# All values of a block in one step of a software pipeline, with the context's two multiplications on two engines

**Profile.** One profiled execution on the slowest core, in us unless ns is written; L12 is line 12 of the kernel. 1 busy time (PEld: TensorE's weight loads), 2 busy tenths in 40 slices (PEclk: granted clock), 3 DMA queues, 4 the chain that ended last, 5 costly groups with the idle time before them and its releaser, 6 DMA issues.

```text
span 534.7 us, 9197 instructions
## 1 busy us (share of the span) xinstructions
PE 457.3 (86%) x3314; PEld 362.9 (68%) x3314; DVE 392.7 (73%) x704; ACT 306.5 (57%) x471; POOL 183.5 (34%) x193
## 2 busy tenths in 40 slices
PE   4778989898989897641189999999999999999993
PEld 3443454454545453331089999999999999999993
DVE  3755788897978788758457787777867788777761
ACT  3436547464646543301367776887768777687760
POOL 6590242627354644416002313124131243212411
PEclk9979999999989999866589999999999999999997
DMA  6463030121220202111686766777578775776400
GB/s 179 124 212 109 2 98 1 53 87 57 83 91 1 79 2 80 40 39 70 203 310 222 248 201 213 262 247 246 178 230 273 230 232 182 245 258 223 130 21 21
DMA packets 56334, 77.30 MB, mean 145 GB/s; under 512 B 9163, under 2 KB 47180, under 8 KB 56289
## 3 DMA queue, kind: packets, MB, share of 16 engines
q1 hardware_dynamic: 52272, 65.51, 38.3%
q0 software_dynamic: 4016, 11.20, 6.0%
HBM read 65.50 MB, written 11.77 MB: 145 GB/s over the span
## 4 chain that ended last, share of the span: by engine, by line
PE 43%; DMA 2%; DVE 2%; ACT 2%; issue 1%; SPq 1%; POOL 0%; POOLq 0%
PE O L1403 19%; PE S L1390 15%; PE T L1390 8%; DMA g<-bins 2%; DVE h_l L1328 1%; PE X L1376 1%; ACT h_h L1288 1%; ACT h_f L1284 1%; DVE w_l L1310 0%; POOL out L1253 0%; DVE xe L1323 0%; SPq L284 0%; SPq L1227 0%; SPq L283 0%; DVE o L1342 0%
## 5 line engine op out<-in xcount | busy, mean ns | idle before, releaser
L1253 POOL DMA_INDIRECT out<-o,o_idx x39 | 64.8, 1662 | 210.3 <-DVE o L1342 174.3
L1403 PE MATMUL O<-w_h,h_h 128*128 128x256 f32 x312 | 91.8, 294 | 2.7 <-DVE h_l L1328 2.3
L1403 PE MATMUL O<-w_h,h_l 128*128 128x256 f32 x312 | 88.2, 283 | 0.0
L1403 PE MATMUL O<-w_l,h_h 128*128 128x256 f32 x312 | 88.2, 283 | 0.0
L1390 PE MATMUL S<-xeT_h,w_h 128*128 128x256 f32 (+1 forms) x240 | 67.8, 283 | 2.1 <-DVE xeT_l L1333 2.1
L1390 PE MATMUL S<-xeT_l,w_h 128*128 128x256 f32 (+1 forms) x240 | 68.1, 284 | 0.0
L1390 PE MATMUL S<-xeT_h,w_l 128*128 128x256 f32 (+1 forms) x240 | 68.0, 283 | 0.0
L1328 DVE TENSOR_TENSOR h_l<-h_f,h_h 128x512 fp32r<-128x512 f32 x78 | 51.9, 689 | 21.5 <-ACT h_h L1288 21.5
L1315 DVE TENSOR_TENSOR w_l<-w_raw,w_h 128x2048 fp32r<-128x2048 f32 x23 | 52.7, 2290 | 16.1 <-ACT w_h L1275 16.1
L1403 PEld LDWEIGHTS O<-w_h,h_h 128*128 128x128 f32 x312 | 59.4, 190 | 5.3 <-DVE h_l L1328 2.9
L1403 PEld LDWEIGHTS O<-w_l,h_h 128*128 128x128 f32 x312 | 59.6, 191 | 0.0
(11 more groups left out here) (193 smaller groups left out, 1030.3 us busy)
## 6 DMA issues: line engine op xcount, KB each, us to landing
w_raw<-W SPq DMA_DIRECT2D x46, 1024.0 KB, 7.0
g<-bins SPq DMA_DIRECT2D x16, 260.0 KB, 2.8
xt<-x SPq DMA_DIRECT2D x8, 512.0 KB, 4.8
pay<-x SPq DMA_DIRECT2D x8, 512.0 KB, 3.5
bins<-padding POOLq DMA_DIRECT2D x2, 1170.0 KB, 8.2
mi<-mask SPq DMA_DIRECT2D x8, 128.0 KB, 4.9
miT<-maskT SPq DMA_DIRECT2D x8, 128.0 KB, 2.7
g<-bins SPq DMA_DIRECT2D x7, 130.0 KB, 2.1
```

The source lines that it names most:

```text
L1253: pool.indirect_dma_start(out=out_rows, out_offset=bass.IndirectOffsetOnAxis(ap=o_idx[b.h][:, t:t + 1], axis=0), in_=o_sb[b.h][:, t, :], i ...
L1403: mm = pe.matmul(O[t][:, 0:H], hh[b.h][:, f, z], ww[b.h][:, f, :], start=(f == 0 and n == 0), stop=(f == FC - 1 and n == 2))
```

**Timings so far.**

- time, median of 3 runs: 535.43 us (534.21 to 535.65)
- profiled execution, its own time: 536.53 us
- its span: 534.7 us
- PE busy: 457.3 us (86%)
- DVE (VectorE) busy: 392.7 us (73%)
- ACT (ScalarE) busy: 306.5 us (57%)
- POOL (GpSimd) busy: 183.5 us (34%)
- 16 reciprocals of 128x512 on DVE: 53.5 us, 3342 ns each
- 16 multiplications `ctxn<-cn,rden` on DVE: 692 ns each, median (691 to 1390)
- from z (L785) to the one-hot's end (L810) in the step of the rows below: 4.0 us

**Task.**

```python
x = x + tanh(g_xattn[0]) * xattn(layernorm(x), ctx, ctx, mask)   # x: (4, 1024, 256), ctx: (4, 64, 256)
x = x + tanh(g_ffn[0]) * ffn(layernorm(x))

# xattn: 16 heads of 16 columns, 64 keys in each of 4 batches
scores = einsum('bhqd,bhkd->bhqk', qh, kh) / sqrt(16)
scores = where(mask == 0, -1e9, scores)
ctx = einsum('bhqk,bhkd->bhqd', softmax(scores), vh)
return concat(ctx) @ Wo.T + bo
# ffn: 8 experts, 256 -> 1024 -> 256
route = sigmoid(x @ Wr + br)
out = sum over e of (argmax(route) == e) * (gelu(x @ W1[e]) @ W2[e])
return out * max(route)
```

**Patch.** All values of a block are computed in its step `b`. TensorE issues the second group's values after the third token score of the step, and ScalarE's copies follow there. Four instead of eight buffers hold the exponentials. VectorE takes both reciprocals at the step's end, into two buffers, and multiplies only the second half; POOL multiplies the first half. The key scores of the first group start with banks 2 and 3, ahead of the wait for the X banks. The turned logits go to `O[0]` instead of `SC[0]`, so that the wait for the routing's one-hot moves from the projection to the first group's values.

```diff
-        NPB = 8
+        NPB = 4
-        rden = sb("rden", [P, BLK], f32, A)
+        rden = [sb(f"rden{i}", [P, BLK], f32, A) for i in range(HC)]
...
@@ POOL @@
+                def first_context(b):
+                    pool.wait_ge(s["chain_ctx"], HC * b.k + 1)
+                    pool.wait_ge(s["den_ready"], 4 * b.k + 2)
+                    wait(pool, s["wo_done"], T * b.k)
+                    pool.tensor_tensor(ctxn[:, 0, :], cn[:, 0, :], rden[0][:], ALU.mult).then_inc(s["ctx_done0"], 1)
...
                         scatter(d)
+                    if b is not None:
+                        first_context(b)
...
@@ ScalarE, step @@
                         route_exp(d)
-                    if c is not None and b is not None:
-                        sums(c, 1)
...
                         x1_copy(c)
-                    if b is not None and a is None:
+                    if b is not None:
                         sums(b, 1)
...
@@ VectorE, context(b, c) @@
-                    wait(dve, s["ctx_done"], 2 * b.k + c)
-                    cch.link(dve.reciprocal(rden[:], den[:, c, :]))
-                    wait(dve, s["wo_done"], T * b.k)
-                    dve.tensor_tensor(ctxn[:, c, :], cn[:, c, :], rden[:], ALU.mult).then_inc(s["ctx_done"], 1)
+                    wait(dve, s[f"ctx_done{c}"], b.k)
+                    cch.add(dve.reciprocal(rden[c][:], den[:, c, :]))
+                    if c == 1:
+                        cch.sync()
+                        wait(dve, s["wo_done"], T * b.k)
+                        dve.tensor_tensor(ctxn[:, c, :], cn[:, c, :], rden[c][:], ALU.mult).then_inc(s["ctx_done1"], 1)
...
                         first(n, d)
-                    if c is not None:
-                        context(c, 1)
...
                         context(b, 0)
+                        context(b, 1)
...
@@ TensorE, key_scores @@
-                        pe.wait_ge(s["xnT_ready"], HC * min(b.k + 2, NBLK))
-                        wait(pe, s["x1T_ready"], HC * (b.k - 1))
-                        wait(pe, s["zT_ready"], b.k - 1)
...
-                    for j in range(4 * g, 4 * g + 4):
+                    for j in (4 * g + 2, 4 * g + 3, 4 * g, 4 * g + 1):
                         wait(pe, s["exp_done"], NPAIR * b.k + j - 3)
+                        if g == 0 and j == 0:
+                            pe.wait_ge(s["xnT_ready"], HC * min(b.k + 2, NBLK))
+                            wait(pe, s["x1T_ready"], HC * (b.k - 1))
+                            wait(pe, s["zT_ready"], b.k - 1)
...
@@ TensorE, values @@
+                    if g == 0:
+                        wait(pe, s["onehot_ready"], b.k - 1)
...
@@ TensorE, project @@
-                    pe.wait_ge(s["ctx_done"], 2 * b.k + 1)
-                    wait(pe, s["onehot_ready"], b.k)
+                    pe.wait_ge(s["ctx_done0"], b.k + 1)
...
@@ TensorE, turn_logits @@
-                    pe.wait_ge(s["mx_ready"], min(c.k + 3, NBLK))
-                    pe.transpose(SC[0][:, 0:P], zT[:], identf[:]).then_inc(s["zT_done"], 1)
+                    pe.wait_ge(s["den_ready"], 4 * min(c.k + 2, NBLK))
+                    pe.transpose(O[0][:, 0:P], zT[:], identf[:]).then_inc(s["zT_done"], 1)
...
@@ TensorE, step @@
-                    if c is not None and b is not None:
-                        values(c, 1)
...
                         token_scores(a, 2)
-                    if b is not None and a is None:
+                    if b is not None:
                         values(b, 1)
```

More of the change, by code:

```diff
@@ L255, in build @@
             "tok_scored", "max_done", "mxT_done", "mx_ready",
-            "tsc_done", "exp_done", "pv_done", "ctx_done", "wo_done",
+            "tsc_done", "exp_done", "pv_done", "ctx_done0", "ctx_done1", "wo_done",
             "x1_done",
@@ L276, in build @@
         kT = p_f[0][:].rearrange("p (c b k) -> p c b k", c=HC, b=B)
-        wo_t = rden[:].rearrange("p (c n) -> p c n", c=HC)
+        wo_t = rden[0][:].rearrange("p (c n) -> p c n", c=HC)
         w_in = [[s[f"w{n + 1}_in{i}"] for i in range(2)] for n in range(2)]
@@ L576, in sums @@
                         act.wait_ge(s["setup_dve"], SETUP_DVE)
-                    wait(act, s["ctx_done"], 2 * (b.k - 1) + g + 1)
+                    wait(act, s[f"ctx_done{g}"], b.k)
                     act.copy(den[:, g, :], O[1][:]).then_inc(s["den_ready"], 1)
@@ L785, in route @@
                     rch.link(dve.tensor_tensor(
-                        z[:], SC[0][:, 0:P].rearrange("p (t e) -> p t e", t=T)[:, :, 0:E],
+                        z[:], O[0][:, 0:P].rearrange("p (t e) -> p t e", t=T)[:, :, 0:E],
                         pay[c.h][:, :, C_RSTD].unsqueeze(2).broadcast_to([P, T, E]), ALU.mult))
@@ L1059, in values @@
                         pe.wait_ge(s["exp_done"], NPAIR * b.k + 4 * g + j + 1)
-                        pe.matmul(O[0][STRIP * j:STRIP * (j + 1), :], vbd[:, g, j, :], p_f[4 * g + j][:], start=True, stop=True)
+                        pe.matmul(O[0][STRIP * j:STRIP * (j + 1), :], vbd[:, g, j, :], p_f[j][:], start=True, stop=True)
                     for j in range(4):
-                        pe.matmul(O[1][STRIP * j:STRIP * (j + 1), :], head_ones[:], p_f[4 * g + j][:], start=True, stop=True)\
+                        pe.matmul(O[1][STRIP * j:STRIP * (j + 1), :], head_ones[:], p_f[j][:], start=True, stop=True)\
                           .then_inc(s["pv_done"], 1)
                 def project(b):
-                    pe.wait_ge(s["ctx_done"], 2 * b.k + 1)
-                    wait(pe, s["onehot_ready"], b.k)
+                    pe.wait_ge(s["ctx_done0"], b.k + 1)
                     k = min(b.k + 2, NBLK)
@@ L1074, in project @@
                         if c == 1:
-                            pe.wait_ge(s["ctx_done"], 2 * b.k + 2)
+                            pe.wait_ge(s["ctx_done1"], b.k + 1)
                         for t in range(T):
```

**Estimate beforehand.** VectorE and TensorE were taken to bound the attention stage in turn. The moved values' 13 us, less about 4 us from key scores and drain, made +9 us: 544 us, 8 times in 10 between 530 and 551 us.

**After the run.** The kernel now needs 2.2% more time.

The changed kernel takes 547.27 us (median of 4 runs, 545.96 to 550.06) against 535.54 us before (median of 4): the ratio is 1.0217 with a 95% interval of 1.0153 to 1.0281.

A forecast was written before the change was run, and what follows sets the result against it.

The forecast's parts named there:

- main cause: Second group's values on TensorE, between third and fourth token score: +1.9 us in each of seven steps, 13 us.
- The term that was missing: TensorE ahead of the queries: the wait for the exponentials stays; no cost was put on it.
- The step that named the wrong holder: First group's values on TensorE: they wait for the routing's one-hot, 10.4 us after the last maximum, against 10.3 us before.
- The conclusion drawn from it: End of a step: projection and residual keep their places within about 0.5 us, as TensorE's order takes the gain.
- What the change gains: Key scores' earlier start after reordering, and drain steps where VectorE's waits close: about 4 us given back.
- The strongest rival: TensorE's gaps absorb the moved values, VectorE's chain sets the period: about 521 us; any gain over 0.3% had 0.24.

**Why the prediction was right, and what it missed.**

The change was forecast to slow the kernel to 544 us, with 530 to 551 us as the range; it was measured at 547.27 us against 535.54 us. Direction, size and main cause were right. That the size came so close is in part luck: the forecast added 13 us for the main cause and took off 4 us; the first was about 3 us too large, the second nearly 2 us, and a third term, of 3.6 us, was not in the sum.

**The main cause** is where the second group's values now stand on TensorE. They are 1.9 us of work that used to fill a wait of TensorE for ScalarE's exponentials; now they stand between the third and fourth token score, where VectorE's maxima wait for TensorE. This costs 8.4 to 9.8 of the 11 us. Cut to a sixteenth of their columns for seven of eight blocks, with TensorE's old gap filled, they took the kernel from 543.63 to 533.87 us and a step from 26.7 to 25.1 us. Made by itself in the kernel before, the move cost 1.7 us a step at full clock, and 25.7 us in all (561.9 against 536.17 us), 9.2 us of which went away with TensorE's gap filled. The forecast said 1.9 us in each of seven steps, 13 us; it was 1.6 to 1.7 us in each of the six steps between the first reciprocals of the first and the seventh block. The step ahead of them shows no delay: that first reciprocal starts at 51.7 us with and without the change, though over all kernels here it varies from 48.6 to 52.9 us. This term was 3 us too large.

**The term that was missing** is TensorE's clock. The forecast noted that the wait ahead of the queries stays, and took it as free. Left unfilled, it holds TensorE idle for 1.97 us in each step; in five of six steps the granted clock then falls from 1.00 to 0.50, and the queries take 5.2 instead of 3.67 us. With eight useless multiplications in the gap the kernel took 543.63 instead of 547.27 us: 3.6 us, of which the six steps show 2.5, most of them 0.6 us each. The other 0.9 us of each slower query group had slack behind it, since the first group's values would then have waited 0.83 us for the one-hot.

**The step that named the wrong holder** was that the first group's values wait for the one-hot, 10.4 us after the last maximum. The one-hot came at 10.15 us, near the forecast, but the values started at 11.0 us, behind the slow queries. The conclusion drawn from it held: the residual starts 15.9 us after the last maximum, 15.8 us before, because what VectorE gains ends in a wait for TensorE. With the gap filled the one-hot did become the holder: the first values waited 0.83 us for it. It was the holder as forecast in one step of the changed kernel, the sixth: there VectorE's small addition took 2.18 instead of 0.19 us beside POOL's large one, and the values waited 0.93 us for the late one-hot.

**What the change gains** was put at about 4 us, from the key scores' earlier start and the drain. Key scores start 1.0 us earlier and queries 0.8 us earlier in a step, but the slower queries eat that; the drain is 1.0 us shorter. The reordering was worth more than its earlier start was expected to give: with the key scores back in their old order, and all else as in the changed kernel, it took 554.82 us, 7.6 us more. It also shortens the idle gap ahead of them to 0.23 us, but how much of the 7.6 us that saves through the clock stays open. The two reciprocals at the end, POOL's multiplication (1.27 us, forecast 1.2 us) and the logits' new bank gain nothing in a usual step: with the values narrow and the gap filled it takes 25.1 us, as before, and the kernel 533.87 us, ratio 0.9963 (0.9935 to 0.9991), some 2 us less. The waits of VectorE that closed (0.89 us for the logits, 1.02 us for the exponential) came back as one wait of 2.8 us for TensorE's ranks, 2.2 us with the gap filled.

**The strongest rival** was that TensorE's gaps absorb the moved values and VectorE sets the period, near 521 us. Even with fifteen sixteenths of that work gone the kernel took 533.87 us. A chain over both engines sets the step there, by the waits in its trace: the reciprocals and the routing up to the one-hot on VectorE, then the first values and the ranks on TensorE, for which VectorE waited 2.16 us.

The sum by the runs: +9.8 us for the place of the values, +3.6 us for the clock, -2.3 us for the rest (533.87 against 536.17 us, the kernel before beside it), 11.1 us in all. These are the differences between one kernel and the next, so they add up by themselves; 11.7 us were measured, against 535.54 us. The split depends on the order: with the values made narrow first, they take off 8.4 us (538.89 us) and the filled gap 5.0 us.

**What to carry to other kernels.**

Work of the bounding engine that fills a wait costs little, and the same work moved between two operations that another engine waits for costs nearly its full length, here 1.6 to 1.7 of 1.9 us: look at both places before moving it. When an order leaves TensorE a gap in each pass of a loop, price the work behind the gap at the lower clock too. An engine relieved of 0.7 us and two waits gained nothing here, because the next thing that it needed came from an engine whose order had not become shorter.

**What the runs showed of the hardware.**

- The granted clock fell from 1.00 to 0.50 behind an idle gap of 1.97 us, in some steps of the kernel with the move alone already behind one of 1.25 us, and not each time: with the same gap of 1.98 us, in the kernel with narrow values, the queries took 3.67 us in one step and 5.37 us in the next. Ten executions of that kernel went from 532.69 to 546.79 us, and from 531.99 to 536.73 us once its gap was filled.
- The move alone lost 9.2 us more without the filler than with it, although the filler adds 1.9 us of multiplications to each of six steps.
- VectorE's multiplication of 128x512 took 1.38 us instead of 0.69 us where it ran beside a POOL addition of 2.36 us, before the change; an addition of 128x32 took 2.18 us instead of 0.19 us beside the same POOL addition, after it; POOL's own multiplication of 128x512 took 1.27 us and ran beside the reciprocals, which kept their 3.3 us.
